# AdaLN block with a two-matrix attention stand-in and an expert layer: GpSimd's attention multiplies and adds in operations of 256 columns

## Chip, core and metric

One Trainium2 chip, one core. The metric is the device time of one execution in microseconds (us). The engines are called PE (TensorE), DVE (VectorE), ACT (ScalarE), POOL (GpSimd) and SP (SyncE, which only issues DMAs here).

## What is computed

The input x has 2048 rows (tokens) of 512 columns. Six vectors of 512 come out of a small modulation product; then two blocks follow, each behind a layer norm:

```python
mod = (_silu(L0_c) @ L0_wmod).reshape(L0_c.shape[0], 6, 1, -1)
sa, ca, ga, sb, cb, gb = (mod[:, 0], mod[:, 1], mod[:, 2], mod[:, 3], mod[:, 4], mod[:, 5])
ga = (2 * (ga >= 0) - 1) * jnp.maximum(jnp.abs(ga), 0.25)
gb = (2 * (gb >= 0) - 1) * jnp.maximum(jnp.abs(gb), 0.25)
h = _layernorm(x, axis=-1) * (1 + ca) + sa
x = x + ga * _L0_attn_ref(h, L0_attn_B, L0_attn_C, L0_attn_D)
h = _layernorm(x, axis=-1) * (1 + cb) + sb
x = x + gb * _L0_ffn_ref(h, L0_ffn_gate_w, L0_ffn_router_bias, L0_ffn_W1, L0_ffn_W3, L0_ffn_W2, L0_ffn_sw1, L0_ffn_sw3, L0_ffn_sw2)
```

`_L0_attn_ref` is tanh(h B^T) C^T + D h, with 256 states; `_L0_ffn_ref` is a mixture of 8 experts of 352, the best 2 for each token, and a shared expert.

The change touches the term `ga * D * h` of the first block alone. With t for the normalised row it is `t * a12[0] + a12[1]`, where a12[0] = D ga (1 + ca) and a12[1] = D ga sa, and it is added to x.

## The kernel before

All 2048 rows lie in SBUF as `x_all`, 16 tiles of 128 rows by 512 columns. A pair is two tiles; there are NP = 8 pairs, and the first stage is a software pipeline over them. In turn `it` the engines work on several pairs at once: pair it is normalised, pair it-1 goes through the transposes and the B product, pair it-2 through the C product and the second layer norm, pair it-3 through the gate, the choice of experts and half of the shared expert. Turns 0 to 4 and 8 to 11 are written out, turns 5 to 7 are a hardware loop (`iterations`). Every engine has its own in-order list for a turn, `body(it, lo, hi)`, written by hand; semaphores join them. After it comes the expert stage, in which PE multiplies tile after tile and POOL fetches weights; it doesn't call the changed code.

The changed function is `with_d` on POOL. For pair p = it-1 it waits for DVE's normalised tiles in `tbuf` (`s_t`), then does two multiplies into `tmpa` (L470), waits for both (`s_xa`), two adds (L473), waits for both (`s_xb`), and one add of 1024 columns into `x_all` (L476, `s_xd`). `s_xa` also tells DVE that `tbuf` is free, and `s_xd` lets DVE's L1155 add the C product to x_all, a turn later.

POOL's list for a turn: `with_d` of pair it-1; the variance plus epsilon (L484) and its power -0.5 (L488) for pair it-2, on 2 columns, which DVE's L1209 waits for (`s_rs2`); the same for pair it (L491, L495), which DVE's L1224 waits for; then `scatter` for pair it-3, which waits for DVE's row numbers (L1053, the last of 20 small routing steps with their semaphore `s_rt`) and issues four indirect DMAs (L511) that put the rows of both tiles into `xs_rows` at the places of their two experts. In turn 1, `with_d` comes behind L495. In turns 8 and 9 of the written-out end, POOL also splits expert weights into a high and a low part (`low`, L460).

DVE's list for a turn, as far as it matters: the low part of the transposed tiles (L1141) and of the next (L1147), x_all plus the C product from PSUM (L1155), statistics (L1161, L1169, L1175, L1181), routing step 0 (L1020), the product of the shared expert (L993), routing step 1 (L1025), the first tile of the second norm (L1196), step 2 (L1027), its second tile (L1196), step 3, the end of the shared expert (L1003), L1209 for both tiles with steps between, L997, L1224 for both tiles with steps up to the mask (L1038), L1235 (`slo`, the low part of tanh's result), L993, and steps 13 to 19 with L1003 and L997 between. In turns 1 and 3 it also splits the shared expert's weights (L1126, pieces of 1408 and 1536 columns). PE's `ranks` (L857) waits for the mask, and the down product of the first tile (L781 to L783) stands behind it on PE's list.

Of the kernel before, what the change touches and what calls it, by code (L numbers as in the profile page):

```python
# [28 lines left out]
ALU = mybir.AluOpType  # L29
# [4 lines left out]
T, D, N, F, E = 2048, 512, 256, 352, 8  # L34
# [41 lines left out]
def build(nc, x, ccol, wmod, bt, ct, dvec, gwt, rb, w_all, consts, out):  # L76
# [4 lines left out]
    with ExitStack() as ctx:  # L81
        def sb(name, shape, dt=F32):
            return ctx.enter_context(nc.sbuf_tensor(name, shape, dt))

        def sem(name):
            return ctx.enter_context(nc.semaphore(name))
# [11 lines left out]
        x_all = sb("x_all", [P, NT, D])  # L98
# [4 lines left out]
        a12 = sb("a12", [P, 2, D])  # L103
# [14 lines left out]
        tbuf = sb("tbuf", [P, 2, D])  # L118
        tmpa = sb("tmpa", [P, 2, D])
# [96 lines left out]
        s_xa, s_xb, s_xd = sem("s_xa"), sem("s_xb"), sem("s_xd")  # L216
# [60 lines left out]
        def live(lag, lo, hi):  # L277
            return lo - lag >= 0 and hi - lag < NP
# [158 lines left out]
        def _(pool):  # L437
# [25 lines left out]
            def with_d(it, lo, hi):  # L463
                if live(1, lo, hi):
                    p = it - 1
                    pool.wait_ge(s_t, p * 2 + 2)
                    if lo > 1:
                        pool.wait_ge(s_xd, p)
                    for j in range(2):
                        pool.tensor_tensor(tmpa[:, j, :], tbuf[:, j, :], a12[:, 0, :], ALU.mult).then_inc(s_xa, 1)  # L470
                    pool.wait_ge(s_xa, p * 2 + 2)
                    for j in range(2):
                        pool.tensor_tensor(tmpa[:, j, :], tmpa[:, j, :], a12[:, 1, :], ALU.add).then_inc(s_xb, 1)  # L473
                    pool.wait_ge(s_xb, p * 2 + 2)
                    xp = x_all[:, bass.ds(p * 2, 2), :]
                    pool.tensor_tensor(xp, xp, tmpa[:, :, :], ALU.add).then_inc(s_xd, 1)  # L476

            def body(it, lo, hi):
                if lo > 1:
                    with_d(it, lo, hi)  # L480
# [15 lines left out]
                if lo == 1:  # L496
                    with_d(it, lo, hi)
# [953 lines left out]
```

## Time and profile before

| | us |
|---|---|
| median of 3 runs | 629.92 (628.85 to 631.08) |
| the profiled execution | 630.82 |
| its span, first to last instruction | 628.9 |
| busy: PE / DVE / ACT / POOL | 568.8 / 334.4 / 177.8 / 241.0 |
| POOL L470, 16 operations of 512 columns | 22.8 |
| POOL L473, 16 operations of 512 columns | 20.7 |
| granted TensorE clock, mean of the span | 0.970 |

Times in rows are us from the span's start. A row of a timeline has the start, the time taken, the engine, the line of the kernel, the operation, what it writes and reads, and how many operations are merged in it (x2); in brackets stands how long the engine sat idle before it and who ended that. The time taken by an operation includes time in which it waits for the hardware after it was issued, so equal operations with different times have waited differently.

### The profile page before, as it was taken

Reading aid. Unit: us, or ns where it says so; the run is one execution under the profiler, and the core shown is the slowest. Engines: PE = TensorE matmul, PEld = TensorE weight load, DVE = VectorE, ACT = ScalarE, POOL = GpSimd, SP = SyncE. Lnnn points to the kernel's source line nnn. Section 1 sums busy time; section 2 is a strip of 40 time slices with the busy share of each in tenths; the row PEclk is TensorE's granted clock in tenths of the full one; section 3 lists DMA queues with packets and bytes.
Section 4 is the critical chain, followed back from the end, with each engine's and each line's share of the span. In section 5 each row is a group of like instructions: output and inputs, shape, how many; then the busy total and the mean of one; then the engine's idle time right before and its main releaser. Section 6 shows DMA issues by size and latency. Waiting matters only on the chain.

```text
span 628.9 us, 11739 instructions
## 1 busy us (share of the span) xinstructions
PE 568.8 (90%) x3304; PEld 509.3 (81%) x3305; DVE 334.4 (53%) x710; ACT 177.8 (28%) x331; POOL 241.0 (38%) x199
## 2 busy tenths in 40 slices
PE   5767889999999977599998999989999999999995
PEld 2445779889889767489997999979999999999994
DVE  1577879789788768532221232222223224766766
ACT  1230533433433331123222232223223222122120
POOL 1386738547547625151017500073461003232231
PEclk9977989999999998799999999999999999999998
DMA  8970556213313323675246752269662224445443
GB/s 316 352 261 1 201 198 243 98 59 113 110 43 117 109 102 130 203 304 209 83 130 217 296 220 82 73 208 347 228 225 70 97 67 151 152 156 168 145 134 117
DMA packets 37560, 102.72 MB, mean 163 GB/s; under 512 B 4256, under 2 KB 4256, under 8 KB 36640
## 3 DMA queue, kind: packets, MB, share of 16 engines
q1 hardware_dynamic: 27952, 53.65, 24.9%
q0 software_dynamic: 9152, 47.98, 21.4%
q10 hardware_dynamic: 432, 0.79, 0.3%
q8 instruction: 13, 0.21, 0.1%
q14 instruction: 11, 0.09, 0.0%
HBM read 71.73 MB, written 30.67 MB: 163 GB/s over the span
## 4 chain that ended last, share of the span: by engine, by line
PE 66%; DVE 15%; issue 7%; POOL 5%; DMA 3%; ACT 1%; SPq 1%; DVEq 0%; POOLq 0%
PE bank L767 11%; PE bank L769 11%; PE bank L768 11%; PE bank L781 6%; PE bank L783 6%; PE bank L782 6%; PE bank L753 4%; PE bank L788 3%; DVE ra L1027 2%; PE bank L729 2%; POOL wlo L460 2%; DVE sel L1020 2%; DMA whi<-w_all 1%; PE bank L839 1%; PE bank L718 1%
## 5 line engine op out<-in xcount | busy, mean ns | idle before, releaser
L767 PE MATMUL bank<-whi,thi 128*128 x416 | 139.5, 335 | 5.3 <-POOL wlo L460 3.4
L768 PE MATMUL bank<-wlo,thi 128*128 x416 | 135.1, 325 | 0.0
L769 PE MATMUL bank<-whi,tlo 128*128 x416 | 134.9, 324 | 0.0
L781 PE MATMUL bank<-whi,gth 128*128 (+1 forms) x204 | 81.8, 401 | 4.5 <-DVE wlo L1126 2.0
L767 PEld LDWEIGHTS bank<-whi,thi 128*128 128x128 f32 x416 | 78.8, 189 | 6.5 <-issue 6.5
L460 POOL TENSOR_TENSOR wlo<-raw,whi 128x1408 f32 (+3 forms) x21 | 68.9, 3304 | 37.7 <-DMA whi<-w_all 37.6
L1360 DVE TENSOR_TENSOR gbuf<-s,bank 128x352 f32<-128x352 f32 x52 | 27.0, 519 | 104.1 <-ACT s L697 103.9
L782 PE MATMUL bank<-wlo,gth 128*128 (+1 forms) x204 | 81.1, 397 | 0.0
L783 PE MATMUL bank<-whi,gtl 128*128 (+1 forms) x204 | 80.9, 397 | 0.0
L1364 DVE TENSOR_TENSOR gtl<-bank,gth 128x384 fp32r<-128x384 f32 x52 | 29.0, 558 | 97.6 <-ACT gth L701 91.8
L768 PEld LDWEIGHTS bank<-wlo,thi 128*128 128x128 f32 x416 | 79.1, 190 | 0.0
L769 PEld LDWEIGHTS bank<-whi,tlo 128*128 128x128 f32 x416 | 78.8, 189 | 0.0
L697 ACT ACTIVATE s<-bank 128x352 f32<-128x352 f32 x52 | 24.1, 464 | 161.9 <-PE bank L769 161.9
L577 POOL DMA_INDIRECT tbuf<-ys_rows,idx x16 | 15.2, 950 | 111.6 <-DVE idx L1329 61.9
L701 ACT ACTIVATE gth<-bank 128x384 fp32r<-128x384 f32 x52 | 25.5, 491 | 101.5 <-PE bank L788 99.5
L511 POOL DMA_INDIRECT xs_rows<-mods,idx x28 | 27.6, 985 | 61.3 <-DVE idx L1053 54.9
L753 PE MATMUL bank<-cst,h 128*128 128x128 f32 x272 | 40.7, 278 | 10.4 <-DMA h<-xs_rows 5.9
L448 POOL DMA_DIRECT2D whi<-w_all x21 | 11.3, 545 | 96.2 <-PE bank L783 94.6
L781 PEld LDWEIGHTS bank<-whi,gth 128*128 128x128 f32 x204 | 38.4, 188 | 11.5 <-DVE wlo L1126 2.1
L1322 DVE TENSOR_TENSOR tlo<-bank,thi 128x512 fp32r<-128x512 f32 x52 | 35.9, 690 | 22.0 <-ACT thi L680 21.6
L783 PEld LDWEIGHTS bank<-whi,gtl 128*128 128x128 f32 x204 | 38.6, 189 | 9.2
L782 PEld LDWEIGHTS bank<-wlo,gth 128*128 128x128 f32 x204 | 38.6, 189 | 6.4
(183 smaller groups left out, 1067.5 us busy)
## 6 DMA issues: line engine op xcount, KB each, us to landing
raw<-w_all POOLq DMA_DIRECT2D x7, 2176.0 KB
whi<-w_all POOLq DMA_DIRECT2D x14, 704.0 KB
h<-xs_rows SPq DMA_DIRECT2D x36, 256.0 KB
ys_rows<-tmpa SPq DMA_DIRECT2D x36, 256.0 KB, 2.0
whi<-w_all POOLq DMA_DIRECT2D x7, 768.0 KB, 13.2
x_all<-wmod SPq DMA_DIRECT2D x4, 1024.0 KB, 9.3
x_all<-x SPq DMA_DIRECT2D x4, 1024.0 KB, 9.1
hs_rows<-h SPq DMA_DIRECT2D x8, 512.0 KB, 2.8
```

The costliest lines, as they stand in the source:

```text
L460: pool.tensor_tensor(wlo[:, bass.ds(off + a, b - a)], raw[:, a:b], whi[:, bass.ds(off + a, b - a)].bitcast(F32), ALU.subtract).then_inc(w_ ...
L511: pool.indirect_dma_start(xs[:, :], bass.IndirectOffsetOnAxis(ap=idx4[is_last(lo)][:, 2 * j + k:2 * j + k + 1], axis=0), hrow[is_last(lo)] ...
L753: mm = pe.transpose(dst[:, k * P:(k + 1) * P], src[:, k * P:(k + 1) * P], ident)
L767: pe.matmul(dst, xh[:, j, a], wh, start=(m == 0), stop=False)
L768: pe.matmul(dst, xh[:, j, a], wl, start=False, stop=False)
L769: mm = pe.matmul(dst, xl[:, j, a], wh, start=False, stop=(m == KD - 1))
L781: pe.matmul(dst, gth[:, a], wh, start=(m == 0), stop=False)
L782: pe.matmul(dst, gth[:, a], wl, start=False, stop=False)
L783: mm = pe.matmul(dst, gtl[:, a], wh, start=False, stop=(m == KF - 1))
L1322: dve.tensor_tensor(xbl[:, j, :], bank[j][:, :], xbh[:, j, :].bitcast(F32), ALU.subtract).then_inc(q["S", "xlo"], 1)
L1360: dve.tensor_tensor(gbuf[:, 0:F], s1[:, :], bank[3][:, 0:F], ALU.mult).then_inc(q["S", "g"], 1)
L1364: dve.tensor_tensor(gtl[:, :], bank[4][:, 0:FP], gth[:, :].bitcast(F32), ALU.subtract).then_inc(q["S", "glo"], 1)
```

## The change

Each multiply and each add of `with_d` is done in two halves of 256 columns, and the last add, one operation of 1024 columns over both tiles before, in four. The semaphores count as before, each raised by the last part. A pair takes 12 POOL operations in place of 5.

```diff
-                    for j in range(2):
-                        pool.tensor_tensor(tmpa[:, j, :], tbuf[:, j, :], a12[:, 0, :], ALU.mult).then_inc(s_xa, 1)
+                    halves = [slice(h * (D // 2), (h + 1) * (D // 2)) for h in range(2)]
+                    for j in range(2):
+                        for h in halves:
+                            ins = pool.tensor_tensor(tmpa[:, j, h], tbuf[:, j, h], a12[:, 0, h], ALU.mult)
+                        ins.then_inc(s_xa, 1)
                     pool.wait_ge(s_xa, p * 2 + 2)
                     for j in range(2):
-                        pool.tensor_tensor(tmpa[:, j, :], tmpa[:, j, :], a12[:, 1, :], ALU.add).then_inc(s_xb, 1)
+                        for h in halves:
+                            ins = pool.tensor_tensor(tmpa[:, j, h], tmpa[:, j, h], a12[:, 1, h], ALU.add)
+                        ins.then_inc(s_xb, 1)
                     pool.wait_ge(s_xb, p * 2 + 2)
-                    xp = x_all[:, bass.ds(p * 2, 2), :]
-                    pool.tensor_tensor(xp, xp, tmpa[:, :, :], ALU.add).then_inc(s_xd, 1)
+                    for j in range(2):
+                        xt = x_all[:, bass.ds(p * 2 + j, 1), :].rearrange("p a d -> p (a d)")
+                        for h in halves:
+                            ins = pool.tensor_tensor(xt[:, h], xt[:, h], tmpa[:, j, h], ALU.add)
+                    ins.then_inc(s_xd, 1)
```

## Rows read from the trace of the kernel before

**Rows 1.** The page: the span, and the chain that ended last, by engine.

```profile
span 628.9 us, 11739 instructions
...
PE 66%; DVE 15%; issue 7%; POOL 5%; DMA 3%; ACT 1%; SPq 1%; DVEq 0%; POOLq 0%
```

**Rows 2.** Timeline of POOL, 160 to 190 us: start us, us, engine, line, operation, [idle before <-releaser].

```profile
163.09 1.06 POOL L511 DMA_INDIRECT xs_rows<-mods,idx  x1 [8.11 <-DVE idx L1053]
...
167.96 2.54 POOL L470 TENSOR_TENSOR tmpa<-tbuf,a 128x512 f32<-128x512 f32 x2
170.59 2.54 POOL L473 TENSOR_TENSOR tmpa<-tmpa,a 128x512 f32<-128x512 f32 x2
173.32 2.63 POOL L476 TENSOR_TENSOR x_all<-x_all,tmpa 128x1024 f32 x1 [0.19 <-POOL tmpa L473]
...
176.18 1.04 POOL L488 TENSOR_TENSOR rs<-ve,mhalf 128x2 f32<-128x2 f32 x1
...
186.71 1.05 POOL L511 DMA_INDIRECT xs_rows<-mods,idx  x1 [8.10 <-DVE idx L1053]
```

**Rows 3.** Timeline of DVE, 160 to 190 us, the same loop turn.

```profile
162.11 0.17 DVE L1053 TENSOR_SCALAR idx<-pos 128x4 uint32 x1
...
169.73 0.82 DVE L1020 TENSOR_TENSOR sel<-sc,rbias 128x16 f32<-128x16 f32 x1
...
172.29 1.38 DVE L1196 SCALAR_TENSOR_TENSOR h<-x_all,mv,mods 128x512 f32<-128x512 f32 x1
173.60 2.38 DVE L1027 TENSOR_TENSOR ra<-sel,rm 128x16 f32<-128x16 f32 x1
...
177.32 0.74 DVE L1209 SCALAR_TENSOR_TENSOR h<-h,rs,mods 128x512 f32<-128x512 f32 x1
...
181.08 0.17 DVE L1038 TENSOR_TENSOR mask<-oh 128x16 bf16 x1
```

**Rows 4.** Timeline of POOL, 57 to 92 us: operations that wait for nobody.

```profile
61.11 0.69 POOL L495 TENSOR_TENSOR rs<-ve,mhalf 128x2 f32<-128x2 f32 x1
66.58 3.48 POOL L540 TENSOR_TENSOR raw<-raw,mods 128x1536 f32<-128x1536 f32 x1 [4.78 <-DVE mods L984]
70.02 2.53 POOL L470 TENSOR_TENSOR tmpa<-tbuf,a 128x512 f32<-128x512 f32 x2
...
75.23 2.38 POOL L476 TENSOR_TENSOR x_all<-x_all,tmpa 128x1024 f32<-128x1024 f32 x1
```

**Rows 5.** Timeline of DVE, 57 to 92 us.

```profile
75.67 2.49 DVE L1196 SCALAR_TENSOR_TENSOR h<-x_all,mv,mods 128x512 f32<-128x512 f32 x1
...
79.50 0.75 DVE L1209 SCALAR_TENSOR_TENSOR h<-h,rs,mods 128x512 f32<-128x512 f32 x1 [0.31 <-POOL rs L488]
```

**Rows 6.** Waits of one loop turn, 161 to 185 us: total us, times, longest us.

```profile
PE bank L857 <- DVE mask L1038: 0.9, 1, 0.9
```

**Rows 7.** Timelines of POOL and then DVE, the first two pairs.

```profile
44.29 5.07 POOL L470 TENSOR_TENSOR tmpa<-tbuf,a 128x512 f32<-128x512 f32 x2
...
52.35 2.37 POOL L476 TENSOR_TENSOR x_all<-x_all,tmpa 128x1024 f32<-128x1024 f32 x1
...
39.03 1.49 DVE L1224 TENSOR_SCALAR tbuf<-x_all,mv,rs 128x512 f32<-128x512 f32 x1 [3.72 <-POOL tmpa L470]
...
41.86 6.38 DVE L1126 TENSOR_TENSOR wlo<-raw,whi 128x1408 fp32r<-128x1408 f32 x2
48.16 1.75 DVE L1235 TENSOR_TENSOR slo<-st,shi 128x512 fp32r<-128x512 f32 x1
```

**Rows 8.** Timelines of POOL and then DVE, 201 to 226 us, a later turn.

```profile
214.24 6.39 POOL L460 TENSOR_TENSOR wlo<-raw,whi 128x1408 fp32r<-128x1408 f32 x2
...
215.06 5.61 DVE L1020 TENSOR_TENSOR sel<-sc,rbias 128x16 f32<-128x16 f32 x1
```

**Rows 9.** Timeline of PE, 57 to 92 us, around a wait.

```profile
85.69 0.50 PE L781 MATMUL bank<-whi,gth 128*128 128x512 f32 x1 [2.01 <-DVE wlo L1126]
...
87.02 0.63 PE L782 MATMUL bank<-wlo,gth 128*128 128x512 f32 x1
```
## The prediction

> **What bounds the kernel now.** I read the page first, then the chain of waits in order of time, then the timelines of POOL and DVE over one turn of the attention loop. The page [rows 1] shows POOL with only 5% of the chain that ended last, and that share misleads: all of the code that changes runs in the first 200 of 629 us, in eight sets of operations (pair 0 to 7), and the question is what ends last inside a turn there. Past 208 us no changed line runs, and a delay made before it is simply added.
>
> A turn of the loop lasts 23.6 us: POOL's first scatter starts at 163.09 and again at 186.71 [rows 2]. I follow the turn round. DVE writes the row numbers (L1053, 162.11) [rows 3]; POOL has been waiting 8.11 us for just that, and issues four scatter DMAs (163.09 to 167.94) [rows 2]. Behind them on its in-order queue stands the changed set: two multiplies from 167.96, two adds from 170.59, one add of 1024 columns from 173.32 to 175.95, and then the variance step and L488, which ends at 177.22 [rows 2]. DVE's L1209 needs that result and starts at 177.32; its chain of small routing steps ends with the mask at 181.08 [rows 3]. PE has run dry by then and waits 0.9 us for the mask [rows 6]; its down products follow, and DVE's next row numbers close the ring, for which POOL waits 8.10 us again [rows 2]. So the set lies on a closed ring, with no cover. PE would be ready 0.9 us earlier than the ring lets it go.
>
> The trace's chain goes another way through 173 to 176 us: through DVE, not POOL. DVE's L1027 works on 16 columns and takes 2.38 us; L1020, as small, takes 0.82; L1196 takes 1.38 [rows 3]. Each of these reads two tensors in SBUF, and each ends when a POOL operation ends (L1027 at 175.98, POOL's L476 at 175.95). In the turn before the loop L1196 takes 2.49 us, again through to the end of L476 [rows 5]. DVE waits for POOL's hold on SBUF here, and shorter POOL operations must shorten those waits. What decides is whether anyone profits. DVE's L1209 comes behind them but also behind L488, and L488 ends 0.1 us before it starts [rows 2, 3]; where DVE is not held as long, it sits idle 0.31 us until L488 has ended [rows 5]. So taking all of the DVE waits away gains 0.1 us a turn, as POOL's own work is the limit behind them.
>
> **The change, part by part.**
>
> *Fixed cost of the added operations.* A set has 5 operations before and 12 after, 7 more, over the same 3072 columns. Free of waits, two of 512 columns take 2.53 us, one of 1024 takes 2.38, one of 1536 takes 3.48 [rows 4]. From 1265 ns for 512 and 3480 for 1536: 2.16 ns a column, and 1265 - 512 x 2.16 = 0.16 us that doesn't depend on columns. The 1024 fits (0.16 + 2.21 = 2.37). An operation of 256 then takes 0.71 us, and the set grows by 7 x 0.16 = 1.1 us. The trace has no 256; bounds are 0.5 (some of the fixed part overlaps once no semaphore stands between) and 1.8 (0.25 each, issue being slower than a short operation). I take 1.1, since three sizes lie on the line.
>
> *Who gets in between.* Waits for the hold go both ways. Before, POOL lost 0.25 us in L476 (2.63 against 2.38) and 0.35 in L488 (1.04 against 0.69), 0.6 in all [rows 2, 4], as the two L1196 came in at its ends. With 12 short operations both L1196, and L1027, will come in between them, each L1196 holding SBUF for about 0.6 us of its free 0.74 while POOL stands: 1.2 us in place of 0.6, so +0.6 a turn (from 0, if DVE gets no turn before POOL's row of operations is over, to +0.8 with the small ones as well). Does DVE get in between two POOL operations with no semaphore between? Early on it does: DVE's second L1126 and POOL's two L470 alternate, and the L470s take 5.07 us in place of 2.5 [rows 7]. After scatters it doesn't: L1020 waits 5.61 us through both L460s, though they are two instructions [rows 8]. I take the first for the adds (they follow a semaphore wait) and the second for the multiplies (they follow the scatters).
>
> The Trainium skill, SBUF — State Buffer, section on SBUF's two separate sides, calls the shared ports an exclusive lock held "for the whole instruction"; by it alone every DVE wait would be capped at one POOL operation of 0.7 us. The wait of 5.61 us across two instructions disagrees with that cap [rows 8]. The same skill, GPSIMD Engine Reference, section on instruction dispatch, says that a core starts the next Pool instruction without waiting for the others, which would keep the ports held across a row of instructions; both rules leave this sum within its bounds.
>
> *One turn.* 1.1 + 0.6 - 0.1 = +1.6 us (from +0.9 to +2.3). L1209, the mask, PE's wait, the down products and the next scatter all move by it, PE's wait from 0.9 to 2.5. The sets at 97, 121, 144, 168 and 192 us (pairs 3 to 7) are such turns: 5 x 1.6 = 8.0. The set at 70 us (pair 2) is on POOL's path too [rows 4, 5]; there the old loss was larger, so 1.1 + 0.3 = +1.4.
>
> *Pairs 0 and 1, 36 to 55 us.* Here DVE is what is held: L1224 1.49 us for half a microsecond of work, two L1126 6.38 in place of about 3.1, L1235 1.75 [rows 7] in place of 0.69. PE waits for L1235. With short operations DVE would be through some 3 us earlier (about 46.9 in place of 49.9). But POOL gets later: its two sets would end at 54.7 [rows 7] + 2 x 1.1 + about 1 of added DVE holds = 58, then two L1196 that now fall inside, 59.2, and the variance and L488 (0.95 together) put its result at 60.2, against just before 61.11 [rows 4], when its next operation started. That leaves 0.8 us of gain (from 0, if POOL is slower still, to 2.8, if it isn't). I take 0.8, since both paths meet at that result.
>
> The multiply's semaphore now comes with its second half, and x_all's last add with its fourth quarter; nobody is let go before the whole was done anyway, and the reader of x_all (DVE's L1155) comes a whole turn later. Those two cost nothing, covered by some 13 us.
>
> *The sum.* The profiled execution took 630.82 us (span 628.9 and 1.9 around it), 0.9 above the median of 629.92. +8.0 + 1.4 - 0.8 = +8.6: 639.4 for that execution, 638.5 against the median. With a turn at +0.9 and the full early gain: 5.4 - 2.8 = +2.6, 632.5. With a turn at +2.3 and no early gain: 13.8, 643.7.
>
> **The rivals.**
>
> *PE's clock falls (slower than forecast).* PE's wait a turn grows to about 2.5 us. Before, after a wait of 2.01 us at 83.7 to 85.7, the 512-column matmuls ran 0.63 us apiece in place of 0.40 (the granted clock went to 1.2 GHz) [rows 9], which made that down product some 1.3 us longer; it is on the ring as well. Five turns of it: +6.5, about 645. Against it: waits of 0.9 cost nothing in any turn, and not every wait falls badly. Chance 0.14.
>
> *DVE isn't let in between (slightly less slow).* As in rows 8, everywhere: then the change doesn't do what shorter operations are for, DVE waits for the row's end as before, and a turn costs the 1.1 alone. 6 x 1.1 = 6.6, no early gain, 636.5. Chance 0.10.
>
> *Faster.* One mechanism: the fixed 0.16 us is a pipeline's fill that back-to-back short operations hide, and POOL gets rid of the 0.6 us that it waits for DVE at its ends, as DVE is through before. A turn then gives back 0.5 us (PE's own limit is at 0.9), six turns 3, the early part 2.8: about 624. It decides below 0.6/7 = 0.09 us for an added operation. Against it: operations of 512, 1024 and 1536 columns that stand back to back all carry the 0.16 [rows 4]. Chance 0.07.
>
> *Nothing.* The ring isn't closed where I say (PE's or the scatters' timing has slack that I can't see), and the set's growth is hidden: 629 to 631. Against it: DVE's idle time until L488 [rows 5], and POOL's wait for DVE each turn. Chance 0.07.
>
> **How the numbers follow.** The forecast, 638.5, has a chance of 0.62. Range: 633 to 645.5, which takes in its bounds, most of the clock rival and the 636.5. A measurement of this kernel can tell about 0.3% (1.9 us) from no change. Faster by more: 0.07; within: 0.07; slower by more: 0.86.
>
> **What would show it.** POOL's lines of 256 columns at about 0.71 us apart; a set from 7.9 us to about 9.6; L1027's mean well under 1 us, L1196's under 1.2; DVE idle before L1209 with L488 as releaser, each turn; PE's wait for the mask at about 2.5 us; turns of 25.2 us in place of 23.6; nothing new past 210 us but a shift. L1235 of pair 0 ending near 47. I'd be wrong if the operations are 0.6 us or 0.9 us apart, if turns stay at 23.6, or if the granted clock drops in each turn.

## The result, and the profile after

The changed kernel takes 637.67 us (median of 4, 634.65 to 640.97) against 629.88 before: ratio 1.012, 95% interval 1.0094 to 1.0146. The profiled execution took 636.59 us with a span of 634.7, 5.8 more than before. The page of the changed kernel, against [rows 1]. Its second row here is busy us, share of the span and instructions of each engine, its third the chain that ended last:

```profile
span 634.7 us, 11804 instructions
...
PE 569.5 (90%) x3304; PEld 510.6 (80%) x3305; DVE 321.7 (51%) x710; ACT 177.8 (28%) x331; POOL 251.5 (40%) x255
...
PE 50%; POOL 19%; issue 14%; DVE 10%; DMA 4%; SPq 1%; ACT 1%; POOLq 0%; DVEq 0%
```

POOL has 56 more operations (8 sets, 7 each) and its share of the chain went from 5 to 19%. Line numbers have moved by 8 behind the set, which is L472, L477 and L483 now; the scatters are L519, L488 is L496. One turn on POOL's timeline, which answers to [rows 2]:

```profile
164.96 1.06 POOL L519 DMA_INDIRECT xs_rows<-mods,idx  x1 [8.11 <-DVE idx L1061]
...
169.84 2.82 POOL L472 TENSOR_TENSOR tmpa<-tbuf,a 128x256 f32<-128x256 f32 x4
172.75 3.27 POOL L477 TENSOR_TENSOR tmpa<-tmpa,a 128x256 f32<-128x256 f32 x4
176.20 3.20 POOL L483 TENSOR_TENSOR x_all<-x_all,tmpa 128x256 f32 x4 [0.19 <-POOL tmpa L477]
...
179.63 0.72 POOL L496 TENSOR_TENSOR rs<-ve,mhalf 128x2 f32<-128x2 f32 x1
...
191.34 1.06 POOL L519 DMA_INDIRECT xs_rows<-mods,idx  x1 [9.65 <-DVE idx L1061]
```

Four multiplies take 2.82 us, 0.70 each. From the set's start to the end of L496 it is 10.51 us (169.84 to 180.35), 9.26 before. The same turn on DVE, against [rows 3] (L1028 was L1020, L1204 L1196, L1035 L1027, L1217 L1209, L1046 L1038):

```profile
163.98 0.17 DVE L1061 TENSOR_SCALAR idx<-pos 128x4 uint32 x1
...
171.61 0.45 DVE L1028 TENSOR_TENSOR sel<-sc,rbias 128x16 f32<-128x16 f32 x1
...
174.17 1.25 DVE L1204 SCALAR_TENSOR_TENSOR h<-x_all,mv,mods 128x512 f32<-128x512 f32 x1
175.35 0.70 DVE L1035 TENSOR_TENSOR ra<-sel,rm 128x16 f32<-128x16 f32 x1
175.97 0.74 DVE L1204 SCALAR_TENSOR_TENSOR h<-x_all,mv,mods 128x512 f32<-128x512 f32 x1
...
180.39 0.75 DVE L1217 SCALAR_TENSOR_TENSOR h<-h,rs,mods 128x512 f32<-128x512 f32 x1 [2.37 <-POOL rs L496]
...
184.16 0.17 DVE L1046 TENSOR_TENSOR mask<-oh 128x16 bf16 x1
```

L1035 waits 0.5 us and not 2.2. DVE has done all that it can do by 178.0 (L1039 behind L1204 and L1011) and then stands idle for 2.37 us until POOL's L496: all that the short operations give DVE is turned into waiting. PE's wait for the mask went from 0.9 us [rows 6] to:

```profile
PE bank L865 <- DVE mask L1046: 2.1, 1, 2.1
...
DVE h L1217 <- POOL rs L496: 2.4, 1, 2.4
```

The ring is therefore the one that was read, and its turns are longer. I measure a turn from the first scatter to the next one's first, on POOL's timeline of every profiled execution:

| kernel | first scatter at | turns 4 to 8, us |
|---|---|---|
| before | 92.48 | 23.35, 23.64, 23.62, 23.62, 22.65 |
| changed | 89.47 | 25.80, 24.86, 24.83, 26.38, 23.84 |
| changed, again (e4) | 91.57 | 26.07, 24.85, 26.09, 24.81, 23.86 |

Three turns of the first trace are 1.2 us longer than before, two are 2.45 and 2.76 us longer. In those two the clock fell to its lower level behind the longer wait. Two windows, of a normal turn and of a long one (the granted clock, PEclk, is the third number from the end of a row), and PE's timeline in the long one:

```profile
140.00:165.00 25.00, 22.47 (x147) 20.48 (x146) 18.64 (x48) 9.45 (x17) 15.38 (x21) 1.00 0.23 84
165.00:191.00 26.00, 23.52 (x144) 21.27 (x143) 18.16 (x48) 9.13 (x16) 15.33 (x20) 0.93 0.22 81
```
```profile
184.39 0.18 PE L865 MATMUL bank<-mask,tri_b 128*128 128x16 bf16 x1 [2.11 <-DVE mask L1046]
...
185.31 0.63 PE L789 MATMUL bank<-whi,gth 128*128 128x512 f32 x1
```

The down product behind the mask runs at 0.63 us a matmul in place of 0.40, as in [rows 9]. PE waited 2.0, 1.9, 2.1 and 2.1 us for the mask in turns 4 to 7; the fall came behind the first and the last of these. In the pairs 0 and 1, against [rows 7], POOL first:

```profile
39.30 4.53 POOL L477 TENSOR_TENSOR tmpa<-tmpa,a 128x256 f32<-128x256 f32 x4
43.91 4.54 POOL L483 TENSOR_TENSOR x_all<-x_all,tmpa 128x256 f32<-128x256 f32 x4
...
58.13 0.70 POOL L496 TENSOR_TENSOR rs<-ve,mhalf 128x2 f32<-128x2 f32 x1
...
64.14 3.50 POOL L548 TENSOR_TENSOR raw<-raw,mods 128x1536 f32<-128x1536 f32 x1 [3.97 <-DVE mods L992]
```

And DVE, the same kernel:

```profile
41.10 4.21 DVE L1134 TENSOR_TENSOR wlo<-raw,whi 128x1408 fp32r<-128x1408 f32 x2
45.23 1.21 DVE L1243 TENSOR_TENSOR slo<-st,shi 128x512 fp32r<-128x512 f32 x1
...
49.61 1.29 DVE L1163 TENSOR_TENSOR x_all<-bank,x_all 128x512 f32<-128x512 f32 x2 [1.97 <-PE bank L728]
...
58.87 1.42 DVE L1217 SCALAR_TENSOR_TENSOR h<-h,rs,mods 128x512 f32<-128x512 f32 x2 [2.92 <-POOL rs L496]
```

The L1126s (now L1134) take 4.21 us and not 6.38, L1235 (L1243) ends at 46.4 and not 49.9, and x_all's L1163 starts at 49.61. Then DVE waits 2.92 us for POOL's L496; POOL's L548 starts at 64.14, 2.44 us earlier than before (66.58, [rows 4]).

Only 3.5 of the 5.9 us by which x_all's L1163 comes earlier are L1243's. The rest is PE's clock. PE stands in between with the C product, twelve matmuls; before, then changed:

```profile
49.96 0.80 PE L718 MATMUL bank<-chi,shi 128*128 128x512 f32 x1 [5.56 <-DVE slo L1235]
50.55 0.63 PE L719 MATMUL bank<-clo,shi 128*128 128x512 f32 x1
...
46.50 0.50 PE L726 MATMUL bank<-chi,shi 128*128 128x512 f32 x1 [2.13 <-DVE slo L1243]
46.84 0.40 PE L727 MATMUL bank<-clo,shi 128*128 128x512 f32 x1
```

Behind a wait of 5.56 us the product took 5.5 us (49.96 to 55.48), behind one of 2.13 it took 3.1 (46.50 to 49.61). So the longer wait before went with a fall of the clock as well, though its length alone doesn't decide: in e4 (the changed kernel again, below) the first seven of the twelve run at the lower clock behind a wait of 1.66 us. In the changed kernel POOL's L496 covers those 2.4 us, as DVE waits 2.92 for it.

The 5.8 us add up: -2.44 to L548; +1.00 from there to the end of L496 of turn 3 (13.89 us in place of 12.89); -1.57 up to the first scatter of turn 4, where before a fall of the clock lay in the down product (0.63 us a matmul, [rows 9]) and here none did (the rows below); +6.1 for five turns at about 1.2; and +2.7 for the two falls. That is +5.8. Behind turn 8 nothing is gained or lost. The sum is that of the two profiled executions; the medians are 7.8 us apart, and no trace shows where the other 2.0 lie.

```profile
84.25 0.50 PE L789 MATMUL bank<-whi,gth 128*128 128x512 f32 x1 [2.01 <-DVE wlo L1134]
84.59 0.40 PE L790 MATMUL bank<-wlo,gth 128*128 128x512 f32 x1
```

### The profile page after: what moved, and what is told of

Its sections match the earlier page's. It is cut to its first block, busy times and chain, and to the rows that moved or that the text cites. A ratio compares the mean times of both kernels' runs of the same rounds, so it can differ in the third digit from the quotient of the medians.

```text
span 634.7 us, 11804 instructions
## 1 busy us (share of the span) xinstructions
PE 569.5 (90%) x3304; PEld 510.6 (80%) x3305; DVE 321.7 (51%) x710; ACT 177.8 (28%) x331; POOL 251.5 (40%) x255
## 3 DMA queue, kind: packets, MB, share of 16 engines
q1 hardware_dynamic: 27952, 53.65, 24.7%
## 4 chain that ended last, share of the span: by engine, by line
PE 50%; POOL 19%; issue 14%; DVE 10%; DMA 4%; SPq 1%; ACT 1%; POOLq 0%; DVEq 0%
PE bank L775 8%; PE bank L776 8%; PE bank L777 8%; PE bank L789 5%; PE bank L791 5%; PE bank L790 5%; POOL tmpa L477 4%; POOL x_all L483 4%; POOL tmpa L472 4%; PE bank L761 3%; POOL xs_rows L519 3%; PE bank L796 3%; PE bank L737 2%; POOL wlo L460 2%; DVE sel L1028 2%
## 5 line engine op out<-in xcount | busy, mean ns | idle before, releaser
L460 POOL TENSOR_TENSOR wlo<-raw,whi 128x1408 f32 (+3 forms) x21 | 69.0, 3307 | 36.7 <-DMA whi<-w_all 36.7
L519 POOL DMA_INDIRECT xs_rows<-mods,idx x28 | 27.6, 987 | 62.4 <-DVE idx L1061 56.0
```

The source lines that it names most:

```text
L460: pool.tensor_tensor(wlo[:, bass.ds(off + a, b - a)], raw[:, a:b], whi[:, bass.ds(off + a, b - a)].bitcast(F32), ALU.subtract).then_inc(w_ ...
L519: pool.indirect_dma_start(xs[:, :], bass.IndirectOffsetOnAxis(ap=idx4[is_last(lo)][:, 2 * j + k:2 * j + k + 1], axis=0), hrow[is_last(lo)] ...
```

## The experiments

Theory: the set is a part of a closed ring from turn 3 on, where an added operation costs its fixed 0.14 us, and a longer wait of PE brings falls of its clock; in turns 1 and 2 DVE is what is held, and there short operations gain. Rivals: the loss comes from DVE getting in between POOL's operations; the set isn't on the ring; the early gain is lost again later. "Before" is the kernel before on the same chip in the same call.

### Where: early pairs, later pairs

For e1 the short operations stand under `lo <= 2` (pairs 0 and 1):

```diff
+                    if lo <= 2:
...
+                    else:
+                        for j in range(2):
+                            pool.tensor_tensor(tmpa[:, j, :], tbuf[:, j, :], a12[:, 0, :], ALU.mult).then_inc(s_xa, 1)
...
```

> The short operations for pairs 0 and 1 alone, every later pair whole. Ring theory (the set lies on a closed ring of the loop only from turn 3 on; in the first two turns DVE is what is held): the 2.4 us that L548 came earlier in the changed kernel (64.14 against 66.58) are kept and nothing is lost later, 626 to 628 us. Rival, that the early gain is taken back by a later wait (weights, the fetches): 629 to 631. Rival, that the loss comes from the short operations wherever they are: above 630.

Measured: 626.05 us against 630.09, ratio 0.9954 (0.9936 to 0.9971), turns 23.41, 23.65, 23.62, 23.62, 22.62, first scatter at 88.03. The early gain stays, and later turns are those of before. In its trace L548's counterpart starts at 63.71, 2.9 us earlier than before; another 1.6 us by the first scatter are turn 3's fall of the clock, which this trace doesn't have.

e2 has `lo > 2` in that place (pairs 2 to 7).

> The short operations for pairs 2 to 7 alone. Ring theory: +1.0 in turn 3 and +1.2 in each of turns 4 to 8, +7.0, and with falls of PE's clock on top 637 to 641 us. If the loss had come from the first pairs or from the clock alone: 630 to 633.

Measured: 638.36 us against 630.09, ratio 1.0135 (1.012 to 1.0149), turns 25.86, 24.83, 25.69, 24.79, 23.82. The two parts of the change have different signs: -4.0 and +8.3 us. They don't sum to the whole (+7.5 in the same call, e4), and 3.3 us of difference stay unplaced. Turn 3 may hold most of them, as its fall of the clock comes and goes: from L540 or its counterpart to the first scatter of turn 4 it is 25.90 us before and 26.63 in e4, both with a fall, and 24.32 in e1 and 25.13 in e2, both without. By this stretch alone the parts come to 3.1 us less than the whole in the traces; that it is so in the medians isn't shown.

### The clock

e3 is the changed kernel with PE kept at work during its wait:

```diff
                     up("A", it - 3, 1, 0)
+                    if live(1, lo, hi):
+                        for _ in range(12):
+                            pe.matmul(bank[7][:, 64:64 + N], chi[:, 0, 0:P], bhi[:, 0, :], start=True, stop=True)
                     if not is_last(lo):
```

> The changed kernel, with 12 extra matmuls of 256 columns on PE into an unused part of bank 7, where PE waits for the mask (they add work and no result). Clock theory (two turns of the changed trace are 1.2 and 1.5 us longer than the others because PE's clock fell after its longer wait): no fall between 75 and 215 us, turns all 24.8, and about 635 us with less spread from run to run. Rival (the falls have nothing to do with the wait): 637 to 638 and falls as before. Rival (the wait is no slack, the filler delays the down product): 640 or more.

Measured: 633.54 us (632.90 to 634.01) against 630.09, ratio 1.0057 (1.0045 to 1.007); turns 24.60, 24.85, 24.82, 24.84, 23.85. The waits of PE from 88 to 210 us (the mask is L1049 here):

```profile
PE bank L865 <- DVE mask L1049: 2.4, 4, 0.7
```

e4 is the changed kernel once more.

> The changed kernel once more, nothing else altered, for its spread and a second trace. Ring and clock theory: median 636 to 639 us, runs spread over 5 us as turns with a fall of the clock come and go; turns without one 24.8 us, with one 25.8 to 26.4. Rival (a fixed pattern): the same two turns are long again.

Measured: 637.62 us (636.29 to 638.66), ratio 1.0114 (1.0099 to 1.0129). Its long turns are 4 and 6 (so are e2's), those of the first trace were 4 and 7: turn 4 is long in all three, the second one moves. The spread of 2.4 us is less than the 5 expected. Filling the wait (e3) takes 4.1 us off the median and makes every turn from 5 to 7 the plain 24.8 (turn 8 is a microsecond shorter in every kernel). The two traces are 5.8 us apart (638.66 and 632.90): 2.7 are the two falls in turns 4 to 8, at 1.3 to 1.5 us, 1.3 the fall in turn 3, which e4 has and e3 hasn't, 1.3 lie ahead of L548 (64.94 and 63.68), 0.5 behind turn 8. The spread goes from 2.4 us here, and 6.3 in the first four runs, to 1.1; but e1, without a long wait in turns 4 to 8, spreads over 5.0.

### What an operation costs, and who gets in between

e5 cuts the set into 128 columns:

```diff
-                    halves = [slice(h * (D // 2), (h + 1) * (D // 2)) for h in range(2)]
+                    halves = [slice(h * (D // 4), (h + 1) * (D // 4)) for h in range(4)]
```

> All pairs in operations of 128 columns, 24 in a set. Ring theory with a fixed 0.15 us an operation: 12 more than with 256 make a set 1.8 us longer and each turn 26.6 us; the early gain is eaten (two sets, 3.6 us later); about 650 us, 645 to 655. Rival, that the loss of the change comes from DVE getting in between and not from the number of operations: DVE's operations are as many as before, turns stay near 24.8 to 25.2, about 640.

Measured: 656.43 us against 630.06, ratio 1.0417 (1.0397 to 1.0437), turns 27.74, 28.81, 27.80, 28.15, 26.98. POOL:

```profile
185.83 3.37 POOL L472 TENSOR_TENSOR tmpa<-tbuf,a 128x128 f32<-128x128 f32 x8
```

And DVE, the same kernel:

```profile
170.36 0.75 DVE L1217 SCALAR_TENSOR_TENSOR h<-h,rs,mods 128x512 f32<-128x512 f32 x1 [4.71 <-POOL rs L496]
```

An operation of 128 columns takes 0.42 us, one of 256 0.70: 2.2 ns a column and 0.14 fixed, the line of [rows 4] carried on. DVE waits 4.71 us for POOL. The turns are 1.2 us above the 26.6 expected and the time is 1.4 above the range: PE waited 3.0 to 3.9 us for the mask, and the clock fell in every turn.

e9 adds the operations without the cut:

```diff
                     pool.tensor_tensor(xp, xp, tmpa[:, :, :], ALU.add).then_inc(s_xd, 1)
+                    for n in range(7):
+                        pool.tensor_tensor(spare[:, 2 * n:2 * n + 2], eps_t[:, :], mhalf[:, :], ALU.add)
```

> The kernel before with whole operations, and 7 additional POOL additions of 2 columns behind each set (into a spare tile, they add work and no result). Ring theory, the loss is the operations' fixed 0.14 us: a set is 1.0 to 1.3 us longer, turns 24.5 to 24.9, no early gain, falls of PE's clock as in the changed kernel: 636 to 640 us, more than the changed kernel's loss though DVE is held as long as before. Rival (the loss of the change is DVE getting in between): turns stay 23.6 to 23.8 and about 631.

Measured: 639.33 us against 630.94, ratio 1.0131 (1.0112 to 1.015), turns 24.48, 24.75, 24.73, 26.24, 23.74. POOL:

```profile
179.29 1.54 POOL L479 TENSOR_TENSOR spare<-eps_t,mhalf 128x2 f32<-128x2 f32 x7
...
181.06 0.72 POOL L491 TENSOR_TENSOR rs<-ve,mhalf 128x2 f32<-128x2 f32 x1
```

And DVE, the same kernel:

```profile
177.00 2.37 DVE L1030 TENSOR_TENSOR ra<-sel,rm 128x16 f32<-128x16 f32 x1
...
181.81 0.75 DVE L1212 SCALAR_TENSOR_TENSOR h<-h,rs,mods 128x512 f32<-128x512 f32 x1 [1.02 <-POOL rs L491]
```

DVE is held as before (2.37 us) and yet the turn is 24.7 us, 0.1 short of the change's. So added operations alone can make a loss of this size, and DVE being let in between isn't needed for it. They cost a little more here, 0.17 us each (of the 1.54 us, 0.35 is POOL's wait for L1199, which L488 had before), which is 1.2 in all; in the change it is 1.0 for the operations and 0.25 for DVE's holds. One part of the expectation missed: there is an early gain. L540's counterpart starts at 64.99, 1.6 us earlier, because the seven operations behind pair 0's set let DVE in: L1126's counterpart takes 5.30 us and not 6.38.

e6 has only the last add in four:

```diff
-                    xp = x_all[:, bass.ds(p * 2, 2), :]
-                    pool.tensor_tensor(xp, xp, tmpa[:, :, :], ALU.add).then_inc(s_xd, 1)
+                    halves = [slice(h * (D // 2), (h + 1) * (D // 2)) for h in range(2)]
+                    for j in range(2):
+                        xt = x_all[:, bass.ds(p * 2 + j, 1), :].rearrange("p a d -> p (a d)")
+                        for h in halves:
+                            ins = pool.tensor_tensor(xt[:, h], xt[:, h], tmpa[:, j, h], ALU.add)
+                    ins.then_inc(s_xd, 1)
```

> Only the last add (1024 columns) in four operations; multiplies and adds whole, 8 operations in a set. Ring theory: 3 x 0.15 = 0.45 us a turn plus up to 0.2 for DVE's holds inside it, turns 24.1 to 24.3, the early gain perhaps 1 us: 631 to 634. Rival (holds alone): the two L1196 come in as with the full change, turns near 24.8 and 636.

Measured: 630.37 us against 630.06, ratio 1.0004 (0.9991 to 1.0017), turns 23.90, 24.14, 24.10, 24.12, 23.13. A draw of two effects: POOL's L544 (L540 before) starts 2.96 us earlier, and each turn is 0.5 us longer. The turns are those expected; the time is below the range of 631 to 634, since the early gain was taken at 1 us. So for the early gain the cut of the last add is enough: the two L1126s' counterparts take 4.21 us, as with the full change. It doesn't need the clock either: here the C product ran at 0.63 us a matmul, as before.

```profile
63.62 3.48 POOL L544 TENSOR_TENSOR raw<-raw,mods 128x1536 f32<-128x1536 f32 x1 [4.76 <-DVE mods L988]
```

### The set at another place of POOL's list

e7 is the kernel before with the set behind L495; e8 is the changed kernel with the same move:

```diff
-                if lo > 1:
-                    with_d(it, lo, hi)
                 if live(2, lo, hi):
...
-                if lo == 1:
+                if lo >= 1:
                     with_d(it, lo, hi)
```

> The kernel before, with the set (whole operations) put behind the two variance-and-power steps on POOL's list, where it is off the ring from the scatters to L1209. Ring theory: turns fall to PE's own 22.7 us, 625 us, unless DVE's two-input operations (L1196, L1209, routing steps) now wait for the whole operations of the set, which would keep turns at 23 to 24. Rival (the set isn't on the ring, POOL's place is indifferent): turns stay 23.6, 630.

> The same move with the set in operations of 256 columns. Ring theory: off the ring the 7 added operations cost nothing, and DVE is held for less, so it is no slower than the set moved whole: turns of 22.7 to 23.2, 621 to 626 us. Rival (the added operations cost wherever they stand): turns 1.2 us longer than with the set moved whole.

Measured: e7 656.87 us (ratio 1.0428, 1.0408 to 1.0447), turns 27.29, 27.68, 28.35, 26.28, 25.51; e8 644.29 us (1.0251, 1.022 to 1.0282), turns 26.54, 26.61, 25.46, 26.95, 23.13. Both expectations of the time missed. e7, DVE's timeline:

```profile
163.19 1.33 DVE L1194 SCALAR_TENSOR_TENSOR h<-x_all,mv,mods 128x512 f32<-128x512 f32 x1
164.44 1.26 DVE L1025 TENSOR_TENSOR ra<-sel,rm 128x16 f32<-128x16 f32 x1
...
166.29 1.26 DVE L1027 SCALAR_TENSOR_TENSOR rc<-ra,cst 128x16 f32<-128x16 f32 x1
...
168.14 1.17 DVE L1207 SCALAR_TENSOR_TENSOR h<-h,rs,mods 128x512 f32<-128x512 f32 x1
169.24 2.37 DVE L1031 TENSOR_TENSOR oh<-cst,ri 128x16 f32 x1
...
174.53 0.17 DVE L1036 TENSOR_TENSOR mask<-oh 128x16 bf16 x1
```

Off POOL's ring, the set now runs (162.67 to 171.57) beside DVE's operations on two tensors in SBUF. The five in these rows wait 0.6, 1.1, 1.1, 0.4 and 2.2 us; the mask ends at 174.70, 13 us behind the end of the power step (161.77) that was to set it, where before it came 4 us behind (177.22 and 181.25). PE waits 3.5 us for the mask, and the granted clock is 0.50 from 176 to 180 us. I read the ring as PE and DVE now, with POOL's holds and the falls on it; no run takes the two apart. And here the cut pays: e8 is 12.6 us below e7, with the same seven operations more. The part of the e8 expectation that does hold is that one.

### Faster versions

e10: short operations for pair 0 alone (`lo == 1` in place of `lo <= 2`).

> Short operations for pair 0 alone. Ring theory: DVE is through L1235 of pair 0 as early as with the change, and POOL's set of pair 1 ends 1 us earlier than with it, so L548 starts near 63.2 (64.14 with the change, 66.58 before): 624.5 to 626 us, not above the version with pairs 0 and 1 (626.05). Rival (pair 1 needs the split as well, as L1196 is held there): 627 to 629.

Measured: 626.34 us against 630.94, ratio 0.994 (0.9925 to 0.9956), not to be told from e1's 0.9954, and 0.3 us above the range. L548's counterpart starts at 62.94, 0.8 us before e1's 63.71, but a fall of the clock at 82 us, absent in e1's trace, takes it back by the first scatter (88.81 against 88.03).

e11: in addition, for later pairs fewer and longer operations:

```diff
-                    for j in range(2):
-                        pool.tensor_tensor(tmpa[:, j, :], tbuf[:, j, :], a12[:, 0, :], ALU.mult).then_inc(s_xa, 1)
+                    pool.tensor_tensor(tmpa[:, :, :], tbuf[:, :, :], a12[:, 0, :].unsqueeze(1).to_broadcast([P, 2, D]),
+                                       ALU.mult).then_inc(s_xa, 2)
```

and the adds in the same way.

> Pair 0 in short operations; for every later pair the two multiplies merged into one operation of 1024 columns and the two adds likewise, 3 operations in a set in place of 5. Ring theory: 2 x 0.14 = 0.28 us less a turn, turns 23.3 to 23.4, as PE has 0.9 us to give: 622.5 to 625 us. Rival (DVE's longer waits for operations twice as long now end last): turns of 23.6 or more and no faster than the split of pair 0 alone.

Measured: 624.68 us against 630.94, ratio 0.991 (0.9894 to 0.9925), turns 23.17, 23.43, 23.39, 23.39, 22.43: 0.2 us less each. It beats both kernels, by the opposite of the change from turn 2 on.

e12 cuts L460's operations of turns 8 and 9 in e11, behind the scatters, in four parts each, to see what stands behind [rows 8].

> The fastest version so far (pair 0 split, later sets merged, 624.68 us) with POOL's three L460 operations of 1408, 1408 and 1536 columns in turns 8 and 9 in four parts each. If DVE's L1020 gets in between parts, its 5.61 and 4.14 us waits fall under 1 us; the second (no power step behind it) gives about 3 us, the first about 1 as L488 still stands behind the parts: 620 to 622 us. Rival (in this place POOL keeps its hold across its row of operations, as the trace before seemed to show): both waits stay and grow by 0.14 us a part: 625 to 626.

Measured: 626.36 us against 629.31, ratio 0.9951 (0.9938 to 0.9965), slower than e11's 0.991. POOL:

```profile
209.32 7.21 POOL L462 TENSOR_TENSOR wlo<-raw,whi 128x352 fp32r<-128x352 f32 x8
...
232.43 3.89 POOL L462 TENSOR_TENSOR wlo<-raw,whi 128x384 fp32r<-128x384 f32 x4
```

And DVE, the same kernel:

```profile
210.13 6.43 DVE L1041 TENSOR_TENSOR sel<-sc,rbias 128x16 f32<-128x16 f32 x1
...
231.85 4.51 DVE L1041 TENSOR_TENSOR sel<-sc,rbias 128x16 f32<-128x16 f32 x1 [1.53 <-ACT sc L655]
```

DVE's 16-column L1041 (L1020 before) waits 6.43 us through eight operations and 4.51 us through four. It isn't let in between them at all (it ends at 216.56 and 236.36, the rows at 216.53 and 236.32). Its waits grew by 0.8 and 0.4 us against e11's (5.61 and 4.13), and they end last, so the cut costs.

## Why the prediction was right, and where it wasn't

The forecast was 638.5, measured 637.67, but the agreement of the totals is better than that of the terms, and part of it is luck: for the profiled execution, from which the terms come, the forecast was +8.6 us and +5.8 was measured.

**The ring.** Right. L1217 waits for POOL each turn, PE for the mask (2.1 us measured, 2.5 forecast), and e9 lengthens the turn with operations that touch nothing else.

**Fixed cost of seven operations**, forecast 1.1 us: 0.70 us for one of 256 columns (0.71 forecast), so 12 x 0.70 - 7.44 = +1.0 measured. Right.

**Who gets in between**, forecast +0.6 a turn: oversized. L477's and L483's rows lose 0.46 and 0.39 us against the free 2.81; before it was 0.25 and 0.35. So +0.25. A hold of L1196 costs POOL about 0.4 us, and I had taken 0.6. (I had also read that L1196 ends with a POOL operation; it ends at 173.67, 0.54 us behind the end of L473 at 173.13 [rows 2, 3].) The turn is +1.2 and not +1.6, five of them 6.1 and not 8.0; turn 3 is +1.0 and not +1.4.

**L1020 behind the scatters.** I took it that it isn't let in between the multiplies. It is: L1028 ends at 172.06, and the multiplies, 0.70 us each, end at 172.66, so it came in ahead of the last of them. That cost nothing, as DVE had time there.

**Pairs 0 and 1**, forecast 0.8 us of gain, measured 2.44, near the upper bound. DVE was through L1235 as forecast (46.4, forecast 46.9). The term that failed is again the size of DVE's holds: I had added 2.2 us of them (1, and 1.2 for the two L1196). POOL's two sets ended at 57.90, 3.2 us later than before, of which the 14 operations are 2.0 and so the holds 1.2; the power step ended at 58.83 and not 60.2. A term is missing as well: PE's clock behind L1235, worth 2.4 us of the C product, which POOL's power step happened to cover.

**The clock.** A rival with a chance of 0.14, priced at five turns; it came in two of five in each trace of the changed kernel, +2.7 us in the first. The likeliest case left it out. e3 shows it: 4.1 us less with PE kept busy.

By the measured terms without the clock in turns 4 to 8 the sum is 6.1 + 1.0 - 2.4 - 1.6 = +3.1 (the 1.6 is turn 3's fall, which before had and this run hadn't); e3, whose trace has no fall from 72 us on, is at +3.45. The step of the prediction that failed is the assumption that a longer wait of PE leaves its clock alone in the likeliest case; the oversized holds made up for it. The range (633 to 645.5) would have held without the falls too, but only just: e3 is at 633.5. Its lower end had been set at 633, though the lower bounds add up to 632.5.

The Trainium skill, SBUF — State Buffer, the section on SBUF's two separate sides, says that of DVE and POOL the one that starts first gets the shared ports for its whole instruction while the other is blocked. This fits the adds: L1035 waits 0.5 us behind a 256-column operation and 2.2 behind one of 1024. A cap of the wait at one operation, which I worked out from it, fits neither [rows 8] nor e12.

## What to carry to other kernels

Before making one engine's operations shorter so that another is let in, find which of the two ends last there: where it is the held one the cut gains (pair 0; e8 against e7, 12.6 us), where it is the holder each added operation is paid in full, and merging gains (e11). The same function can stand on both sides in one kernel, so cut by place and not by line. When an edit lengthens a wait of PE, count a fall of its clock into the likeliest case, and when it shortens one, a fall that goes away, and look at turns one by one, since the median mixes turns with and without.

## What the hardware showed that wasn't expected

DVE's wait for POOL isn't bounded by one POOL operation. Behind the scatters, L1041 is held through eight operations of 0.9 us (e12), yet L1028 gets in before the last of four of 0.70 (the changed kernel), with four scatters ahead in both. In turn 8 it even gets in ahead of the second; POOL, then DVE:

```profile
196.23 2.81 POOL L472 TENSOR_TENSOR tmpa<-tbuf,a 128x256 f32<-128x256 f32 x4
...
196.83 0.22 DVE L1028 TENSOR_TENSOR sel<-sc,rbias 128x16 f32<-128x16 f32 x1
```

And in e5 the same small operation waits 0.9 to 2.2 us through multiplies of 0.42 us, and gets in about 0.5 us before the row's end. The Trainium skill, GPSIMD Engine Reference, section on instruction dispatch, says that each of POOL's cores goes on to its next instruction without the others. A reading with it would be that some cores start on the row later, being still busy with the last scatter (0.96 us), so that there is seldom an instant at which all are between two operations. Turn 8 fits that only if the late ones lag by about one multiply of 0.70 us, and no run here shows a core's own times. Behind a semaphore wait DVE got in between two operations each time in the turns read of these two kernels. It stays open.

PE's clock: the same wait of 2.01 us in turn 3 was followed by a fall before [rows 9] and by none in the changed run; waits of 0.7 to 0.9 us in turns 4 to 7 of the kernel before never were. Runs of the same changed kernel lie up to 6.3 us apart (634.65 to 640.97), those with PE filled 1.1. Falls seem not to be all of it: two of the four runs, at 636.59 and 640.97, have the same mean granted clock of 0.971. Only the profiled runs have traces, so what the rest is stays open.
